# Output stage of an attention and expert kernel: block-sized places in SBUF, 512 KB loads, eight PSUM banks

### What is the reference?

```python
x = L0_attn_h                       # (4, 512, 256) float32
xn = _layernorm(x, axis=-1)
x = x + _L0_attn_ref(xn, ...) + _L0_ffn_ref(xn, ...)
# attention ends with
out = out.transpose(0, 2, 1, 3).reshape(B, S, H * V_HEAD)
return out @ w_o
# experts end with
out = jnp.zeros((T, h), yb.dtype).at[slot_token].add(slot_out)
```

### Which lines change?

x, and the two halves of the expert sums, get a place in SBUF for all 16 blocks. x is loaded in four 512 KB transfers once the last value product is done, ahead of the wait for the last scatter-add; the two halves in eight more after it. GpSimd first adds the two halves and then x. The final add writes over x, and the store goes from there. Banks 0 to 7 are used in turn instead of 0 to 3; the fifth block first waits until the four banks of the loop are free. The loops are written out.

```diff
-        MA, MB, XR, OUT = ([lot(H) for _ in range(4)] for _ in range(4))
+        MA, MB, XR = (lot(NB * H).rearrange("p (j n) -> p j n", n=H) for _ in range(3))
...
+            sp.wait_ge(s_pv, UNITS // 2)
+            for b in range(B):
+                j = slice(b * QB, b * QB + QB)
+                sp.dma_start(XR[:, j, :], x_d[:, j, :]).then_inc(s_bl[b], 16)
             sp.wait_ge(s_add, 16 * PAIRS)
-            sp.wait_ge(s_pv, UNITS // 2)
...
-            for n in range(4):
-                load_base(n, n)
-            with sp.Fori(0, B - 1) as b:
-                for n in range(4):
-                    store(n, b * 4 + n)
-                    load_base(n, b * 4 + n + 4)
-            for n in range(4):
-                store(n, (B - 1) * 4 + n)
+            for b in range(B):
+                j = slice(b * QB, b * QB + QB)
+                sp.dma_start(MA[:, j, :], moe_v[0][:, j, :]).then_inc(s_bl[b], 16)
+                sp.dma_start(MB[:, j, :], moe_v[1][:, j, :]).then_inc(s_bl[b], 16)
+            for j in range(NB):
                 sp.wait_ge(s_o, j + 1)
+                sp.dma_start(out_d[:, j, :], XR[:, j, :]).then_inc(s_out, 16)
+            sp.wait_ge(s_out, 16 * NB)
...
-                pool.wait_ge(s_bl[n], b * 48 + 48)
-                pool.tensor_tensor(XR[n], XR[n], MA[n], ALU.add).then_inc(s_base, 1)
-                pool.wait_ge(s_base, (b * 4 + n) * 2 + 1)
-                pool.tensor_tensor(XR[n], XR[n], MB[n], ALU.add).then_inc(s_base, 1)
+                pool.wait_ge(s_bl[j // QB], 48)
+                pool.tensor_tensor(MA[:, j, :], MA[:, j, :], MB[:, j, :], ALU.add).then_inc(s_moe, 1)
+                pool.wait_ge(s_moe, j + 1)
+                pool.tensor_tensor(XR[:, j, :], XR[:, j, :], MA[:, j, :], ALU.add).then_inc(s_base, 1)
...
-                dve.wait_ge(s_base, j * 2 + 2)
-
-                after(dve, s_out[n], b * 16)
-                dve.tensor_tensor(OUT[n], bank[:, n, 0:H], XR[n], ALU.add).then_inc(s_o, 1)
+                dve.wait_ge(s_base, j + 1)
+                dve.tensor_tensor(XR[:, j, :], bank[:, j % 8, 0:H], XR[:, j, :], ALU.add).then_inc(s_o, 1)
...
-                after(pe, s_o, b * 4 + n - 3)
+                b, n = j // QB, j % QB
+                after(pe, s_o, j - 7)
...
-                        ins = pe.matmul(bank[:, n, 0:H], o[x], WVO[:, w, hp, :], start=(hp == 0 and k == 0),
+                        ins = pe.matmul(bank[:, j % 8, 0:H], o[x], WVO[:, w, hp, :], start=(hp == 0 and k == 0),
...
-            for b in range(B):
-                pe.wait_ge(s_olo, NT * (b + 1))
-                for n in range(4):
-                    project_out(b, n)
+            for j in range(NB):
+                pe.wait_ge(s_olo, NT * (j // QB + 1))
+                if j == 4:
+
+                    pe.wait_ge(s_y, PAIRS)
+                    pe.wait_ge(s_olo, UNITS // 2)
+                project_out(j)
```

More of the change, by code:

```diff
@@ L282, in mla_moe_kernel @@
             sem(n) for n in ("s_f", "s_xbt", "s_eg", "s_hd", "s_hm", "s_hmt", "s_y", "s_add"))
+        s_moe = sem("s_moe")
         s_base, s_bl, s_fin, s_o = sem("s_base"), [sem(f"s_bl{n}") for n in range(4)], sem("s_fin"), sem("s_o")
-        s_out = [sem(f"s_out{n}") for n in range(4)]
+        s_out = sem("s_out")
         block = ctx.enter_context(nc.Block())
@@ L429, in _ @@
             refill(HP - 1, True)
+            sp.wait_ge(s_pv, UNITS // 2)
+            for b in range(B):
+                j = slice(b * QB, b * QB + QB)
+                sp.dma_start(XR[:, j, :], x_d[:, j, :]).then_inc(s_bl[b], 16)
             sp.wait_ge(s_add, 16 * PAIRS)
-            sp.wait_ge(s_pv, UNITS // 2)
             moe_v = [moe_d[a * MROWS:a * MROWS + T, :].rearrange("(j p) n -> p j n", p=P) for a in range(2)]
[L436 to L441, removed]
-                sp.wait_ge(s_o, j + 1)
-                sp.dma_start(out_d[:, one(j), :].rearrange("p a n -> p (a n)"), OUT[n]).then_inc(s_out[n], 16)
-            for n in range(4):
-                load_base(n, n)
-            with sp.Fori(0, B - 1) as b:
-                for n in range(4):
-                    store(n, b * 4 + n)
-                    load_base(n, b * 4 + n + 4)
-            for n in range(4):
-                store(n, (B - 1) * 4 + n)
-            for n in range(4):
-                sp.wait_ge(s_out[n], 16 * B)
+            for b in range(B):
[3 more added lines that the diff above has]
+            for j in range(NB):
+                sp.wait_ge(s_o, j + 1)
+                sp.dma_start(out_d[:, j, :], XR[:, j, :]).then_inc(s_out, 16)
+            sp.wait_ge(s_out, 16 * NB)
         @block.gpsimd
@@ L564, in _, with base @@
             add_rows((PAIRS - 1) % 4, PAIRS - 1)
-            def base(n, b):
-                pool.wait_ge(s_bl[n], b * 48 + 48)
-                pool.tensor_tensor(XR[n], XR[n], MA[n], ALU.add).then_inc(s_base, 1)
-                pool.wait_ge(s_base, (b * 4 + n) * 2 + 1)
-                pool.tensor_tensor(XR[n], XR[n], MB[n], ALU.add).then_inc(s_base, 1)
-            with pool.Fori(0, B) as b:
-                for n in range(4):
-                    base(n, b)
+            def base(j):
+                pool.wait_ge(s_bl[j // QB], 48)
[3 more added lines that the diff above has]
+            for j in range(NB):
+                base(j)
         @block.scalar
@@ L1176, in _, with finish @@
             o_low(UNITS // 2 - 1)
-            def finish(b, n):
-                j = b * 4 + n
+            def finish(j):
                 dve.wait_ge(s_fin, j + 1)
-                dve.wait_ge(s_base, j * 2 + 2)
-                after(dve, s_out[n], b * 16)
-                dve.tensor_tensor(OUT[n], bank[:, n, 0:H], XR[n], ALU.add).then_inc(s_o, 1)
[L1186 to L1190, removed]
+                dve.wait_ge(s_base, j + 1)
+                dve.tensor_tensor(XR[:, j, :], bank[:, j % 8, 0:H], XR[:, j, :], ALU.add).then_inc(s_o, 1)
+            for j in range(NB):
+                finish(j)
         @block.tensor
@@ L1426, in _, with project_out @@
                     experts(g + 4)
-            def project_out(b, n):
-                after(pe, s_o, b * 4 + n - 3)
+            def project_out(j):
+                b, n = j // QB, j % QB
+                after(pe, s_o, j - 7)
                 for hp in range(HP):
```

### What did one profiled run look like?

The page is one execution under the profiler, slowest core; times in us unless marked ns, Lnnn a source line. Parts: engine busy times, 40 slices in busy tenths (PEclk is TensorE's granted clock), DMA queues, the critical chain, the costliest instruction groups (busy, mean ns, idle before and its releaser), DMA issues.

```text
span 574.5 us, 12282 instructions
## 1 busy us (share of the span) xinstructions
PE 518.1 (90%) x4010; PEld 352.4 (61%) x4010; DVE 415.6 (72%) x1141; ACT 361.8 (63%) x1122; POOL 332.0 (58%) x480
## 2 busy tenths in 40 slices
PE   2988985977999879999999999999999999999995
PEld 1554543534455556677666677657676666777884
DVE  5485775898999777777878887878878888773111
ACT  2574777858666666777667777767776777772000
POOL 0110356868889834666655667555676555763654
PEclk9998998999999999999999999999999999999998
DMA  8993520020400131452423434343433325322774
GB/s 243 263 376 115 118 55 20 9 58 8 120 2 0 3 106 34 106 113 74 112 73 70 109 77 111 74 91 90 90 100 91 90 75 103 84 32 30 229 213 137
DMA packets 76540, 56.11 MB, mean 98 GB/s; under 512 B 28864, under 2 KB 74816, under 8 KB 76352
## 3 DMA queue, kind: packets, MB, share of 16 engines
q1 hardware_dynamic: 69328, 45.51, 28.5%
q0 software_dynamic: 6144, 9.44, 9.7%
q10 hardware_dynamic: 1008, 0.39, 0.3%
HBM read 38.82 MB, written 13.34 MB: 91 GB/s over the span
## 4 chain that ended last, share of the span: by engine, by line
PE 52%; DVE 17%; issue 11%; POOL 8%; ACT 6%; DMA 4%; SPq 1%; POOLq 0%; DVEq 0%; ACTq 0%
PE psum L1346 13%; PE psum L1357 10%; PE psum L1325 5%; PE psum L1327 5%; PE psum L1326 5%; PE psum L1377 4%; DVE small L1094 3%; PE psum L1216 3%; POOL work L513 2%; DMA queries<-in_L_attn_w_kv_b_dram 2%; ACT queries L702 2%; POOL work L569 2%; DVE work L1003 2%; POOL work L571 2%; PE psum L1387 2%
## 5 line engine op out<-in xcount | busy, mean ns | idle before, releaser
L513 POOL TENSOR_SCALAR work<-work,small 128x32 f32<-128x32 f32 (+15 forms) x224 | 111.0, 504 | 113.3 <-DVE small L1100 113.0
L765 ACT ACTIVATE work<-psum,small 128x512 f32<-128x512 f32 (+3 forms) x256 | 131.9, 525 | 11.7 <-DVE small L1094 10.6
L1094 DVE TENSOR_REDUCE small<-psum 128x2 f32<-128x832 f32 (+15 forms) x128 | 92.4, 722 | 36.0 <-PE psum L1329 33.6
L1346 PE MATMUL psum<-constants,work 128*128 128x128 f32 x640 | 96.3, 280 | 5.0 <-POOL work L513 3.7
L1346 PEld LDWEIGHTS psum<-constants,work 128*128 128x128 f32 x640 | 69.3, 141 | 33.2 <-issue 16.4
L1357 PE MATMUL psum<-work,values 128*64 128x256 f32 x640 | 80.8, 381 | 2.5 <-DVE work L1111 1.9
L1285 PE MATMUL psum<-work 128*128 128x512 f16 x320 | 80.0, 382 | 1.2 <-ACT queries L611 1.2
L773 ACT ACTIVATE work<-psum 128x512 f32<-128x512 f32 (+3 forms) x128 | 56.0, 437 | 35.3 <-PE psum L1346 35.0
L1111 DVE COPY work<-psum 128x512 f32<-128x512 f32 (+3 forms) x128 | 62.1, 485 | 17.3 <-PE psum L1346 15.1
L1325 PE MATMUL psum<-keys_t,queries 128*128 128x448 f16 (+15 forms) x256 | 69.9, 279 | 1.4 <-DVE queries L1011 1.4
L1327 PE MATMUL psum<-keys_t,queries 128*128 128x448 f16 (+15 forms) x256 | 69.9, 279 | 0.0
(11 more groups left out here) (142 smaller groups left out, 938.9 us busy)
## 6 DMA issues: line engine op xcount, KB each, us to landing
work<-in_L_ffn_w_gate_dram SPq DMA_DIRECT2D x32, 192.0 KB, 2.9
work<-in_L_ffn_w_up_dram SPq DMA_DIRECT2D x32, 192.0 KB, 3.5
work<-in_L_ffn_w_down_dram SPq DMA_DIRECT2D x32, 192.0 KB, 3.8
moe_sums<-queries SPq DMA_DIRECT2D x1, 4224.0 KB, 19.4
work<-moe_sums SPq DMA_DIRECT2D x32, 128.0 KB, 2.5
queries<-in_L_attn_h_dram SPq DMA_DIRECT2D x4, 512.0 KB, 12.0
queries<-in_L_attn_w_o_dram SPq DMA_DIRECT2D x2, 1024.0 KB, 17.2
token_rows<-work SPq DMA_DIRECT2D x1, 2048.0 KB, 8.0
```

Of the source, the lines that this page charges most:

```text
L513: pool.tensor_scalar(x, x, rinv[:, g % 4, s:s + 1], 1.0, ALU.mult, ALU.mult).then_inc(s_nrm[s], 1)
L765: ins = act.activation(PR[g % 4][:, s, 0:n], bank[:, 2 * (g % 2) + s, 0:n], ACT.Exp, bias=nmax[:, g % 4, s:s + 1], accum_out=sums[:, g % 4 ...
L1094: dve.tensor_reduce(nmax[:, g % 4, :], bank[:, x:x + 2, 0:keys(t)], AX.X, ALU.max, negate=True)\
L1346: ins = pe.transpose(bank[:, 4 + s, k * P:(k + 1) * P], PR[g % 4][:, s, k * P:(k + 1) * P], ident)
```

### How long did it take before?

| what | value |
|---|---|
| median of three runs | 575.14 us |
| profiled execution, its own time | 576.25 us |
| span of the profile | 574.5 us |
| TensorE matmuls busy | 518.1 us (90%) |
| VectorE busy | 415.6 us (72%) |
| ScalarE busy | 361.8 us (63%) |
| GpSimd busy | 332.0 us (58%) |
| the 384 matmuls of the output stage (L1435), from 520 us on | 42.3 us busy |
| first add of GpSimd (L569), 16 times | 11.6 us busy, 724 ns each |
| second add of GpSimd (L571), 16 times | 11.6 us busy, 723 ns each |
| final add of VectorE (L1184), 16 times | 6.8 us busy, 425 ns each |

### What was expected?

The prediction took TensorE's matmuls to bound the output stage almost wholly. With TensorE's pause and GpSimd's late end removed, the last final add starts 2.5 us earlier and the end stays: 575.14 - 2.5 = 572.6 us, range 570.6 to 575.2 us.

### Faster or slower?

The kernel now needs 1.1% less time.

The kernel with the change takes 569.1 us (median of six runs, 567.4 to 570.1) against 575.6 us for the kernel before on the same chip (six runs). The ratio is 0.989, with a 95% interval from 0.986 to 0.991: 1.1% faster, 6.5 us. The profiled execution of after was the fastest of its six, 567.4 us with a span of 565.6 us.

What follows compares the result with a forecast made beforehand.

Steps and rivals of the forecast that it cites:

- The end after it, one 128 KB store, stays: Behind the last final add: the closing stretch, taken as one 128 KB store, was to keep its length, with no gain.
- The output stage is bound by TensorE, 42.25 us of matmuls, and the pause of 1.27 us goes: Output stage: 384 matmuls set its length; eight banks remove the pause after the fourth block, so matmuls end near 566.3 us.
- The last final add starts 2.5 us earlier: End of the output stage: the last final add was to start at about 566.4 instead of 568.9 us.
- GpSimd needs about 1.65 us a block and ends before the matmuls: Bases in the output stage: sixteen blocks take 26.5 us, so GpSimd ends near 563.5 us, before the matmuls.
- The first base starts at about 537 us, 13 us into the stage: Start of GpSimd's bases: x and the first megabyte of sums take some 10.5 us; before, it started at 533.71 us.
- The path that was named for the other side: Early x traffic delays the last scatter-add, GpSimd ends at 572 us, kernel takes 578.3 us; slower by over 0.5%: chance 0.06.
- two remainders: Output stage: TensorE's pause of 1.27 us and GpSimd's end 1.4 us behind the matmuls, both removed by the change.
- The waits of GpSimd, 17.2 us, counted as off the path: Output stage: GpSimd's waits for loads, 17 us, were to vanish without any further gain in time.

### Why was the prediction wrong?

The forecast was 572.6 us, 2.5 us less than before, with a range down to 570.6. It came 569.1 us, 6.5 us less, below the range. Faster by over 0.5% had been given a chance of 0.40.

**The main cause of the gain** is that GpSimd finishes its last add 3.2 us before the last final add starts; before, it finished just as that add started. Its drain, a closing instruction of about 6 us that used to end last of all, now runs beside the last matmuls and the last store and is over just before that store lands. The smaller half is that TensorE runs its 384 matmuls without a pause and releases the last final add itself. Shown: one memset of 0.1 us that keeps GpSimd to the end raised the changed kernel from 569.1 to 573.8 us; the old kernel with nothing but its last four bases moved from GpSimd to VectorE fell from 575.7 to 571.7 us. Of the 5.8 us that the output stage became shorter in the traces, 3.0 us lie behind the start of the last final add and 2.8 us ahead of it.

**"The end after it, one 128 KB store, stays": wrong, and the step that failed.** The prediction took the 5.6 us between the start of the last final add and the end of the span for the add and the store. The closing rows of the trace of before say otherwise: the last store landed at 571.2 us, GpSimd's drain from 568.3 to 574.2 us. With the change this end measured 2.6 us, 3.0 us less. The drain ends about 5.3 us after the end of GpSimd's last work (568.9 to 574.2 before, 559.8 to 565.1 after), while the last store has landed some 2.2 us after the last final add has started (563.0 to 565.2 after). GpSimd therefore has a deadline some 3 us ahead of that add, and the prediction gave it none: it counted GpSimd's earlier end as worth nothing once TensorE was the later. The Trainium skill, VectorE: DVE Perf Modes, section The DRAIN you can't avoid, gives the drains of the launch's own wrapping a constant of about 12 ns on every engine. The drains that close this program are others: their rows carry a line of the kernel, and they measured 5.9 us on GpSimd, 2.2 us on TensorE and 13 ns on SyncE, so the figure of 12 ns is no price for them.

**The output stage is bound by TensorE, 42.25 us of matmuls, and the pause of 1.27 us goes: right for the changed kernel, wrong for the old one.** With the change the matmuls took 42.1 us without a pause, and TensorE released the last final add. The old kernel with eight banks and nothing else lost the pause too, but its last final add still waited for GpSimd, 46.0 us into the stage and not 44.9.

**The last final add starts 2.5 us earlier: right,** 2.8 us counted within the stage.

**GpSimd needs about 1.65 us a block and ends before the matmuls: right, and a little oversized.** The 16 blocks went through from 535.98 to 559.78 us, 1.49 us a block, and the last matmul ended at 562.97 us. The Trainium skill, Perfetto Trace Analysis, section GPSIMD Engine Instruction, advises timing GpSimd by the spacing from start to start and not by the reported durations; here two durations make 1.45 us, and the spacing of a block is 1.49 us.

**The first base starts at about 537 us, 13 us into the stage: 2.1 us too early,** it was 15.1 us; the kernel before had it at 9.7. The sum for it does not close either: 524.3 us for the start of x and 10.5 us for 3.1 MB make 534.8 us, and nothing names the other 2.2. Measured, x and the first megabyte of sums took 15.0 us (520.98 to 535.98): up to the sums' first load the rate was 239 GB/s and not the estimated 300. The path that was named for the other side did open in part: with x on its way, the sums' loads could go out only 9.5 us into the stage in place of 5.6, because the last scatter-add landed later. With x loaded behind the scatter-add they went out at 5.6 us again. The Trainium skill, DMA: Bandwidth & Descriptors, section Queues, rings and completion order, has each DMA engine take turns between its queues by packets; a scatter-add that takes 3.9 us longer beside 2 MB of x fits that, though no run here shows the turns themselves. The late base cost nothing, since eight banks let TensorE go on for 21 us (8 of 16 blocks in 42.1 us) without a base. The same kernel with four banks stopped for 6.6 us and took 579.2 us.

**The pause and GpSimd's late end were taken as two remainders, each with its own cure: misleading.** Alone, the eight banks bring nothing (576.3 against 575.7 us), and the places and large loads without them lose 3.5 us (579.2 us). Only together do they give a stage that TensorE bounds.

**The waits of GpSimd, 17.2 us, counted as off the path: wrong for the old kernel.** From its first add to its last it took 35.2 us there, 10.8 us of them waits for loads, and 23.8 us with the change. That is why it ended 44.9 us into the stage and now ends at 38.9, although it starts 5.4 us later; and its end plus the drain was the end of the old kernel.

What stays open: the median moved by 6.5 us and the stage by 5.8 us. The other 0.7 us is inside the interval of about 1.5 us on either side, and no run tells whether it is real. How the 2.8 us ahead of the last final add would divide between fewer, larger loads, places of their own and the loops written out was not tried. No trace shows the changed kernel's drain standing out at the end, but its margin was only 0.1 us, so a later scatter-add could use it up.

### What carries over to other kernels?

Read the last microseconds engine by engine, closing drains included: an engine with a long drain has an earlier deadline than the others, and here GpSimd must be done some 3 us before the last add of VectorE starts. Give the last small pieces of GpSimd's work to an engine with a short drain; that alone brought 4.0 us here. And when a load is made larger and its first data come later, count how long the engine ahead of it can run on the buffers it has.

### What did the runs show of the hardware that was not expected?

- GpSimd's drain at the end of the program took 5.4 to 6.1 us in all seven traces, 5.4 us behind a lone memset of 0.1 us, and was over about 5.3 us after the end of GpSimd's last work each time; TensorE's took 2.2 us, VectorE's 0.3 to 0.5 us.
- The first loads that wait for the last scatter-add went out 9.5 to 10.8 us into the stage in the three traces with x loaded beside it, and 5.5 to 5.6 us in the four without.
- A pause of 6.6 us in TensorE's matmuls cost another 1.9 us afterwards: the matmuls restarted at 542.0 us at a granted clock of 0.50, which was back at 1.00 from 546 us on. The pause of 1.27 us in the kernel before was followed by a granted clock of 1.00 from 536 to 567 us.
